# Halves side by side on TensorE and a residual carried by the centre tap, in a fused convolution and attention kernel

**Profile.** How to read it: one execution, slowest core, us unless ns; L and a number is a source line. 1 busy time by engine, 2 the same in 40 slices (tenths; PEclk the granted TensorE clock), 3 DMA queues, 4 the chain that set the end, 5 groups by cost and what they waited for, 6 DMA issues and landing times. The chain is left out here.

```text
span 1325.2 us, 30064 instructions; the slowest of 8 cores (1322.8 to 1325.2 us)
## 1 busy us (share of the span) xinstructions
PE 1211.0 (91%) x11194; PEld 540.0 (41%) x11194; DVE 978.5 (74%) x2061; ACT 907.8 (69%) x1947; POOL 848.6 (64%) x515
## 2 busy tenths in 40 slices
PE   2589999999999999999999999999999987569998
PEld 1234444444444444444444444444444432224443
DVE  5367888888888888888888888888888775226665
ACT  3337877777777777777777777777777764225554
POOL 5126787878787878787878787878787866440000
PEclk9779999999999999999999999999999997579999
DMA  5554444444444444444444444444444210010000
GB/s 148 79 175 120 120 119 120 120 120 120 120 120 120 120 120 120 119 122 120 119 124 120 122 121 120 119 120 122 117 127 119 70 36 1 1 25 26 26 26 25
DMA packets 61400, 132.77 MB, mean 100 GB/s; under 512 B 21624, under 2 KB 41480, under 8 KB 61256
## 3 DMA queue, kind: packets, MB, share of 16 engines
q1 hardware_dynamic: 61256, 130.86, 36.0%
HBM read 80.47 MB, written 16.07 MB: 73 GB/s over the span
## 5 line engine op out<-in xcount | busy, mean ns | idle before, releaser
L405 POOL TENSOR_TENSOR sums<-sums,probs 128x1568 f32<-128x1568 f32 x128 | 457.1, 3571 | 70.6 <-ACT probs L740 61.3
L740 ACT ACTIVATE probs<-bank 128x392 f32<-128x392 f32 x768 | 346.2, 494 | 99.9 <-PE bank L878 89.4
L532 DVE TENSOR_REDUCE part_max<-bank 128x1 f32<-128x448 f32 x672 | 366.0, 615 | 14.2 <-PE bank L857 14.2
L878 PE MATMUL bank<-qs,ks 98*128 98x392 f16 x768 | 224.2, 340 | 8.5 <-DMA qs<-row_parts 4.7
L857 PE MATMUL bank<-ks,qs 96*128 96x448 f16 x672 | 204.8, 359 | 1.7 <-DVE part_max L532 1.2
L818 PE MATMUL bank<-parts,conv_centred 128*64 128x392 f16 x1728 | 185.9, 346 | 3.0 <-DVE xn L475 2.1
L373 POOL TENSOR_TENSOR xh<-xh,mask 128x112 f32<-128x112 f32 x128 | 48.0, 396 | 190.9 <-ACT xh L659 190.9
L893 PE MATMUL bank<-probs,vs 128*32 128x392 f32 x1536 | 161.7, 516 | 2.8 <-ACT probs L740 1.6
L878 PEld LDWEIGHTS bank<-qs,ks 98*128 98x128 f16 x768 | 64.5, 97 | 168.5 <-ACT probs L740 95.2
L1126 ACT ACTIVATE h<-l_bank,parameters 128x392 f32<-128x392 f32 x128 | 79.8, 674 | 75.8 <-PE l_bank L1187 75.8
L381 POOL TENSOR_TENSOR low<-xh,high 128x1008 f16<-128x1008 f32 x64 | 128.7, 2034 | 4.5 <-ACT high L666 1.6
(11 more groups left out here) (181 smaller groups left out, 2047.3 us busy)
## 6 DMA issues: line engine op xcount, KB each, us to landing
xh<-in_x_halo_dram SPq DMA_DIRECT2D x32, 1008.0 KB, 9.6
xr<-in_x_own_dram SPq DMA_DIRECT2D x32, 784.0 KB, 7.7
ks<-key_dram SPq DMA_DIRECT2D x96, 196.0 KB, 3.5
parts<-high SPq DMA_DIRECT2D x64, 261.0 KB, 3.8
parts<-low SPq DMA_DIRECT2D x64, 261.0 KB, 4.9
key_dram<-key_parts SPq DMA_DIRECT2D x128, 98.0 KB, 2.3
qs<-row_parts SPq DMA_DIRECT2D x256, 0.2 KB
out_dram<-fin SPq DMA_DIRECT2D x16, 196.0 KB, 1.9
```

The source lines that it names most:

```text
L405: gp.tensor_tensor(sums[:, par, :], sums[:, par, :], group_of(n, g), ALU.add).then_inc(sum_done, 1)
L532: v.tensor_reduce(part_max[:, b, m:m + 1], x_bank[use.bank][:, 0:MW], AX.X, ALU.max).then_inc(x_freed[use.bank], 1)
L740: s.activation(probs_of(n, k), s_bank[g % SB][rows, 0:T], ACT.Exp, scale=scale).then_inc(p_ready, 1)
L878: done = mm(into[:, 0:T], ks[par][0:KS + 2, key_at(k):key_at(k) + P], queries, start=True, stop=True)
```

**Starting point.**

- time, median of 3 runs: 1336.92 us (1334.67 to 1430.18)
- the profiled execution's own time: 1327.0 us
- its span, slowest core: 1325.2 us (1322.8 to 1325.2 over the cores)
- PE busy: 1211.0 us, 91%
- PE weight load busy: 540.0 us, 41%
- DVE / ACT / POOL busy: 978.5 / 907.8 / 848.6 us
- granted TensorE clock, mean by core: 0.960 to 0.964

**Task.**

```python
x = x + _L0_conv_ref(_gn(x), L0_conv_weight)      # x 32x64x56x56; 3x3, padding 1, weights sign(weight)
t = _to_tokens(x)                                 # 32 x 3136 x 64
t = t + _L1_attn_ref(_ln_t(t), W_q, W_k, W_v, W_o, b_o)
t = t + _L1_ffn_ref(_ln_t(t), ...)
x = _from_tokens(t, x)

def _gn(v, G=32, eps=1e-05):                      # mean and variance over each pair of channels and the image
    return ((g - m) / jnp.sqrt(s + eps)).reshape(v.shape)
def _ln_t(v, eps=1e-05):                          # over the 64 channels of a token
    return (v - m) / jnp.sqrt(s + eps)
def _L1_attn_ref(inputs, W_q, W_k, W_v, W_o, b_o):     # one head, U = 32
    attn = jnp.einsum('bqu,bku->bqk', Q, K) * scale    # Q, K, V = inputs @ W_q, W_k, W_v
    w = jax.nn.softmax(attn, axis=-1)
    out = jnp.einsum('bqk,bku->bqu', w, V)
    return jnp.einsum('bsu,ud->bsd', out, W_o) + b_o + inputs
def _L1_ffn_ref(x, ...):                          # 8 experts, two hidden layers of 64, batch norm and relu
    feat = jnp.mean(x, axis=0)
    w = jax.nn.softmax(feat @ Wr + br, axis=-1)
    ...
    return jnp.einsum('bfed,fe->bfd', y, w)
```

**Modification.** The two halves (even and odd columns) of var_k, var_v, key and value each get one place, so they stand behind each other in PE's list. The convolution's taps are stored in reversed order within a row; where one input column serves the even output by one tap and the odd output by the neighbouring tap, both are one product of 128 weight columns (six a piece), and the rest stay pairs of 64 columns (three a piece). For pieces 1 to 3 the fp32 product of the raw image with the centring matrix is gone: the centring matrix, times the standard deviation of the group, is added to the centre tap in fp16, its rounding rest goes in as one more pair of 64 columns, and the mean is added while DVE moves the piece out of PSUM. DVE gets the step "taps" and three small instructions for each image, the first product of an image one more column; all other places in AT are new too.

```diff
-    "var_k": (-1.2567, -1.2026),
+    "var_k": (-1.3266,),
-    "var_v": (-1.1753, -1.0925),
+    "var_v": (-1.3038,),
-    "key": (-1.1976, -1.1731),
+    "key": (-1.3047,),
-    "value": (-1.0967, -1.0287),
+    "value": (-1.0893,),
+    "taps": (-2.1871,),
-    "row_rest": (-0.4752,),
+    "row_rest": (0.5106,),
...
-        return [(p, dy) for p in range(PIECES) for dy in range(3)]
+        return [(p, part) for p in range(PIECES) for part in range(3)]
...
+WIDE_TAPS = ((0, 1), (0, 2), (2, 1)), ((2, 2), (1, 1), (1, 2))
+
+
+BOTH_HALVES = ("var_k", "var_v", "key", "value")
...
-             for at, args in zip(places, steps_of(kind), strict=True)]
+             for at, args in zip(places * 2 if kind in BOTH_HALVES else places, steps_of(kind), strict=True)]
...
-        block, pair = sb("block", [P, P]), sb("pair", [P, P])
+        block, pair = sb("block", [P, P]), sb("pair", [P, 2, P])
         mask = sb("mask", [P, CHUNKS, 2])
         eps5 = sb("eps5", [P, 1])
         conv_st, conv_centred = sb("conv_st", [P, TAPS, C], F16), sb("conv_centred", [P, TAPS, C], F16)
-        tap_mean, centring = sb("tap_mean", [P, TAPS]), sb("centring", [P, P])
+        tap_mean, centring = sb("tap_mean", [P, TAPS]), sb("centring", [P, C])
+        centre_row, centre_low = sb("centre_row", [P, 2, 3, C], F16), sb("centre_low", [P, 2, C], F16)
+        tap_whole, deviation, centred_mean = sb("tap_whole", [P, C]), sb("deviation", [P, 2]), sb("centred_mean", [P, 2])
...
-        sq2, rstd2 = sb("sq2", [P, T]), sb("rstd2", [P, T])
+        sq2 = sb("sq2", [P, T])
+        rstd2 = sq2
...
-                    wait(sp, residual_ready, PIECES * (n - 1))
+                    wait(sp, residual_ready, PIECES * (n - 2) + 1)
...
+                            v.tensor_copy(centred_mean[:, par:par + 1], x_bank[use.bank][:, 2:3]).then_inc(means_saved, 1)
...
+                            v.reciprocal(deviation[:, par:par + 1], gs[:]).then_inc(deviation_ready, 1)
...
+                        elif kind == "taps":
+
+                            wait(dve, conv_done, PIECES * (n - 1))
+                            if n == 0:
+                                dve.wait_ge(weights_ready, TAPS)
+                                dve.wait_ge(centring_ready, 1)
+                            dve.wait_ge(deviation_ready, n + 1)
+                            v.scalar_tensor_tensor(tap_whole[:], centring[:], deviation[:, par:par + 1], conv_centred[:, TAPS // 2, :], ALU.mult, ALU.add).then_inc(tap_chain, 1)
+                            v.scalar_tensor_tensor(centre_row[:, par, 1, :], centring[:], deviation[:, par:par + 1], conv_centred[:, TAPS // 2, :], ALU.mult, ALU.add).then_inc(tap_chain, 1)
+                            dve.wait_ge(tap_chain, 2 * n + 2)
+                            v.tensor_tensor(centre_low[:, par, :], tap_whole[:], centre_row[:, par, 1, :], ALU.subtract).then_inc(taps_ready, 1)
...
-                                v.tensor_copy(piece(xn, p), c_bank[:, 0:T]).then_inc(residual_ready, 1)
+                                if p == 1:
+                                    dve.wait_ge(means_saved, n + 1)
+                                v.tensor_scalar(piece(xn, p), c_bank[:, 0:T], centred_mean[:, par:par + 1], None, ALU.add).then_inc(residual_ready, 1)
...
-                    v.tensor_copy(conv_st[:, tap, :], turned)
+                    place = tap // 3 * 3 + 2 - tap % 3
+                    v.tensor_copy(conv_st[:, place, :], turned)
...
-                    v.tensor_scalar(conv_centred[:, tap, :], turned, mean, None, ALU.subtract).then_inc(weights_ready, 1)
+                    if tap in (3, 5):
+                        for j in range(2):
+                            v.tensor_scalar(centre_row[:, j, 5 - tap, :], turned, mean, None, ALU.subtract)
+                    v.tensor_scalar(conv_centred[:, place, :], turned, mean, None, ALU.subtract).then_inc(weights_ready, 1)
...
-                v.tensor_tensor(centring[:], ident[:], block[:], ALU.subtract).then_inc(centring_ready, 1)
+                for h in range(2):
+                    rows, cols = slice(h * C, (h + 1) * C), slice(h * C, (h + 1) * C)
+                    last = v.tensor_tensor(centring[rows, :], ident[rows, cols], block[rows, cols], ALU.subtract)
+                last.then_inc(centring_ready, 1)
...
+                            wait(act, x2_ready, n // 2)
...
-                            mm(bank[:, 0:2], pair[:], mv2[:], start=True, stop=True).then_inc(x_filled[use.bank], 1)
+                            mm(bank[:, 0:2], pair[:, 0, :], mv2[:], start=True, stop=True)
+                            mm(bank[:, 2:3], pair[:, 1, :], mv2[:, 0:1], start=True, stop=True).then_inc(x_filled[use.bank], 1)
                         elif kind == "conv":
 
-                            p, dy = a
+                            p, part = a
                             chunks = parts[:, 2 * p * HALO:2 * (p + 1) * HALO, :].rearrange("p (m r) w -> p m r w", m=2)
-                            if dy == 0:
+                            if part == 0:
                                 pe.wait_ge(parts_loaded, 4 * 16 * (n + 1))
                                 wait(pe, residual_ready, PIECES * n + p)
-                            weights = conv_centred if p else conv_st
-                            for dx in range(3):
-                                for j in range(2):
-                                    into = c_bank[j * C:(j + 1) * C, 0:T].rearrange("p (m r w) -> p m r w", m=2, w=QUADS)
-                                    done = mm(into, weights[:, dy * 3 + dx, :], chunks[:, :, dy:dy + CR, column(j + dx)],
-                                              start=dy + dx == 0, stop=p == 0 and dy + dx == 4)
-                            if dy == 2:
+                            taps = conv_centred if p else conv_st
+                            if part < 2:
+                                for dy, shift in WIDE_TAPS[part]:
+                                    row = taps[:, 3 * dy:3 * dy + 3, :]
+                                    if p and dy == 1:
+                                        pe.wait_ge(taps_ready, n + 1)
+                                        row = centre_row[:, par, :, :]
+                                    into = c_bank[:, 0:T].rearrange("p (m r w) -> p m r w", m=2, w=QUADS)
+                                    mm(into, row[:, 2 - shift:4 - shift, :].rearrange("p t o -> p (t o)"), chunks[:, :, dy:dy + CR, column(shift)],
+                                       start=(dy, shift) == WIDE_TAPS[0][0], stop=False)
+                            else:
+                                narrow = [(dy, taps[:, 3 * dy + 2, :], 0, taps[:, 3 * dy, :], 3) for dy in range(3)]
                                 if p:
-
-                                    for j in range(2):
-                                        done = mm(c_bank[j * C:(j + 1) * C, 0:T], centring[:, j * C:(j + 1) * C], piece(xr[:, par, :], p), start=False, stop=True)
+                                    narrow.append((1, centre_low[:, par, :], 1, centre_low[:, par, :], 2))
+                                for place, (dy, even, even_shift, odd, odd_shift) in enumerate(narrow):
+                                    for j, weights, shift in ((0, even, even_shift), (1, odd, odd_shift)):
+                                        into = c_bank[j * C:(j + 1) * C, 0:T].rearrange("p (m r w) -> p m r w", m=2, w=QUADS)
+                                        done = mm(into, weights, chunks[:, :, dy:dy + CR, column(shift)], start=False, stop=place == len(narrow) - 1)
                                 done.then_inc(conv_done, 1)
...
-    return {"ident": ident, "block": block, "pair": pair}
+    return {"ident": ident, "block": block, "pair": np.concatenate([pair, pair @ (ident - block)], axis=1)}
```

More of the change, by code:

```diff
@@ L61 @@
 AT = {
[L62 to L78, removed]
-    "var_k": (-1.2567, -1.2026),
-    "var_v": (-1.1753, -1.0925),
[L81 to L88, removed]
-    "key": (-1.1976, -1.1731),
-    "key_scale": (-1.0656, -1.0222),
@@ L91 @@
-    "key_high": (-1.1395, -1.1048),
-    "key_low": (-0.9882, -0.9636),
-    "key_move": (-1.1408,),
-    "value": (-1.0967, -1.0287),
[L95 to L106, removed]
-    "row_rest": (-0.4752,),
[L108 to L124, removed]
+    "load": (-4.2403,),
+    "stats": (-3.4683, -3.4550, -3.4317, -3.3873),
+    "moments": (-3.3334,),
+    "pair": (-3.2332,),
@@ new lines @@
+    "root": (-3.0808,),
+    "taps": (-2.1871,),
+    "shift": (-3.0704,),
+    "norm": (-3.0643, -3.0454),
+    "mask": (-2.0171, -1.9766),
+    "high": (-3.0266, -3.0089),
+    "low": (-1.9578, -1.9066),
+    "part_move": (-2.7267,),
+    "conv": (-2.2725, -2.2491, -2.2478, -2.2050, -2.0894, -2.0460, -2.0211, -1.9918, -1.9791, -1.9008, -1.8668, -1.7847),
+    "residual": (-2.0823, -2.0242, -1.8973, -1.6093),
+    "mean": (-2.0268,),
+    "centre": (-1.9016,),
+    "square": (-1.9205, -1.9085, -1.7561, -1.7223),
@@ new lines @@
+    "var_own": (-1.7520,),
```

(49 more changed lines are left out.)

**Forecast.** PE was taken to bound the attention phase; 1.8, 0.8 to 1.0 and 0.3 us made about 3.0 us an image, of which 2.7, or 86 us, would come through from 1336 us: 1250, predicted as 1248 us, range 1222 to 1282.

**After the run.** The edit cost 2.7% of the run time.

The kernel with the change took 1373.97 us (median of 4 runs, 1370.87 to 1406.94) against 1336.87 us before on the same chip: 1.0271 times, 95% interval 1.024 to 1.0303. It is slower by 2.7%. On this chip some executions of any kernel are some per cent longer, with a lower clock granted to the cores of a die, as the longest one of each kernel here was; the ratios, and the 1388.45 us of one experiment, leave such executions out.

A forecast was written before the change was run, and what follows sets the result against it.

The forecast's parts named there:

- The step that failed: Attention phase, per image: DVE gets six or seven small instructions, 0.6 us, so busy 27.1 us against PE's 28.4.
- The rival that was named: Attention phase: PE waits for the convolution bank and ACT's probabilities; 32 us an image, 1330 us; within 2% had 0.06.
- The time of an image: Attention phase: 358 score products in 480 us, 24 an image, make 32.2 us, of which PE works 31.4.
- The saving on PE: Attention phase: centring products, halves and wide convolution products together save about 3.0 us an image, 96 us over 32 images.
- the fp32 centring products: Pieces 1 to 3: 0.79 us each, replaced by fp16 products of about 0.2 us; saves 0.6 us a piece, 1.8 us.
- the halves behind each other: var_k's first and value's last half stand alone at about 0.86 us; at 0.4 to 0.45 this saves 0.8 to 1.0.
- the wide convolution products: Convolution on PE: fewer, wider products may give 0.3 us more an image.
- the 2.7 forecast: Attention phase: not all of about 3.0 us comes through; 29.5 us an image, 2.7 less, or 86 us.
- PE bounds the attention phase: Attention phase before the change: PE busy 195.3 of 200 us, DVE 164.7, ACT 156.0, POOL 156.9.

The follow-up runs named there:

- one experiment: All operations of the change in the order of the kernel before, with taps behind the residual of piece 0, against the kernel before: 1388.45 us, 1.0463 times.

**Why the prediction was wrong.**

**The main cause.** The prediction was for 1248 us, the kernel took 1374 us. It is slower because in the new order DVE meets GpSimd: in 28 of the 32 images on the profiled core DVE starts an instruction with two SBUF inputs just as GpSimd's sum of probabilities (3.6 to 3.9 us) begins, and is held until that ends. The key subtraction of 0.56 us took 2.23 us in the mean: of each pair one was short and one took 3.9 us. Behind it stands the residual that frees the only convolution bank, so PE waited 1.67 us and then got a clock of 0.61 and 0.54 for 4 us. With the same change and one step moved (the centre taps built one image ahead, so that nothing with two SBUF inputs is issued while that sum runs) the kernel took 1283 us on another chip, where the kernel before took 1327: 0.9653 times, where the change as made gave 1.0271. Those 6.2 points, about 82 us of 1327, are what taking the hold away gave back, with what hangs on it.

Two estimates from the traces bear this out. An image took 34.1 us with the hold and 31.2 us without it, 2.9 us less, which is 81 us over 28 images; the wait of 1.67 us and the clock (0.96 and 0.95 in the two windows of 200 us, so 4 to 5% of 34.1 us) make 3.0 to 3.4 us. And the move also takes about 0.75 us of tap work out of the stretch ahead of the residual. But with the taps left there and the 3.3 us of the hold gone, the residual would have ended at about 514.2 us instead of 517.55, and PE came for the bank at 516.03, so that those 0.75 us alone would not have made PE wait. Moved just behind the key subtraction, where they were held instead, the taps left the kernel at 1.026 times: the hold was handed on to the first of them (3.57 us instead of 0.28).

**The step that failed: that DVE "would be busy 27.1 us against PE's 28.4".** The sum took the duration of every DVE instruction from the trace before, as if it were a property of the instruction. It was one of the place: before, the pair of key subtractions began 0.74 us ahead of GpSimd's sum and went through.

```profile
526.75 1.04 DVE L501 TENSOR_TENSOR key_parts<-keys,key_parts 128x392 f16<-128x392 f32 x2
```
```profile
527.49 3.69 POOL L405 TENSOR_TENSOR sums<-sums,probs 128x1568 f32<-128x1568 f32 x1 [1.32 <-ACT probs L740]
```

After, three tap instructions stand ahead of the pair (512.05 to 512.79 in one image), its lead is 0.10 us (512.70 against 512.80), and the second subtraction meets the sum. DVE worked 31.0 us an image instead of 27.1.

The Trainium skill, "SBUF — State Buffer", section "SBUF: two separate sides", states that VectorE shares one pair of SBUF ports with GpSimd, that this is an exclusive lock between a GpSimd instruction and a VectorE instruction in a 2-port mode or, where GpSimd's reads SBUF, with two SBUF inputs, and that whoever starts first has it for the whole instruction. The traces agree for two SBUF inputs: tap_whole was held from 505.71 to 509.28 beside a sum that ended at 509.18, the residual with one input in PSUM ran in 0.57 us in the middle of such a sum, and where DVE was 0.18 us first, GpSimd's sum took 4.22 instead of 3.57 us. One row fits less well: there the second subtraction starts at 502.8 us, behind the start of the sum's row (502.48), and still goes through. No run here has a 2-port mode in such a place.

**The rival that was named was too small.** The way to the other side was said to be PE waiting for the convolution bank that DVE must empty, at most 1330 us. The place was right; what would make DVE late was not asked, and neither was the clock. The same value products that took 0.86 us (516.25 to 517.11) without the wait took 1.56 us (519.83 to 521.39) after it.

**The time of an image was misread.** It was taken as 32.2 us from a count of score products in a window; from start to start of one instruction it was 32.8 us. So before the change PE worked 32.0 us of an image and not 31.4, and waited 0.8 us.

**The saving on PE was mis-sized.** Read from start to start in the kernel without the hold, against the kernel before:

- the fp32 centring products: a whole piece went from 2.41 to 1.91 us (518.92 to 520.83), 0.5 us for each of three where 0.6 was forecast: 1.5 us;
- the halves behind each other: var_k 0.82, key and var_v 1.89, value 0.86 us, 3.57 in all, against 4.29 before (0.80, 1.81, 0.86, 0.82): 0.7 us, forecast 0.8 to 1.0. But this is spent again: the last half of value, which the forecast took to stand alone, had the products of the remaining probabilities beside it (528.30 below, with the half from 528.27 to 529.09). In the new order these stand alone and hold PE for 0.77 us (513.93 to 514.70);

```profile
528.30 0.51 PE L896 MATMUL bank<-probs_rest,vs 64*32 64x392 f32 x1
```
```profile
513.93 0.84 PE L939 MATMUL bank<-probs_rest,vs 64*32 64x392 f32 x2
```

- the wide convolution products: no gain. Six take 1.20 us, 0.20 each, as much as a pair of 64 columns took; piece 0, which has nothing else, went from 1.73 to 1.83 us. Forecast 0.3 us of gain;
- not counted: the second product of the group means, 0.2 us.

That is 1.1 us an image and not 3.0 (1.5 + 0.7 - 0.8 - 0.1 - 0.2), and PE's busy time fell by 0.9 us, from 32.0 to 31.1 (199.29 / 200 x 31.2). Of DVE the change added about 1 us (27.9 against 26.7 and 27.0, by 163.00 and 164.74 of 200 us at 32.8 us an image) where 0.6 was forecast: three tap instructions of 0.28, 0.28 and 0.23 us, a copy and a reciprocal, and 0.06 us more on each of three moves from PSUM.

What came through without the hold is 1.6 us an image (32.8 to 31.2) of the 2.7 forecast. Only 0.9 us of it is work that left PE. The other 0.7 us is a wait that the forecast did not look at: before, PE waited 0.74 us in each image (11.1 us in 15) for DVE's fold ahead of the projection, and in the kernel without the hold it does not. So without the hold the change would still have missed the forecast: 0.9653 times the 1337 us that the forecast started from is 1290 us, not 1248.

**What was right.** PE bounds the attention phase as long as nothing is held: in the kernel without the hold it is busy 199.3 of 200 us.

**What stays open.** With all operations of the change in the order of the kernel before, the time was 1.0463 times, and without the hold still 1.0313 times. There PE waits for ACT's rstd_k ahead of a key product (1.3 us an image) and for DVE ahead of the convolution. How much each costs was not isolated.

**What to carry to other kernels.**

Look, for every VectorE instruction with two SBUF inputs, at what GpSimd runs when it is issued. A long GpSimd instruction beside it can be a wait of nearly its whole length (3.3 us of a sum of 3.6), it is written in the trace as a longer instruction and not as idle time, and it moves with a small shift of order (a lead of 0.74 us before, 0.10 after). Such instructions belong where GpSimd is idle, or off the chain to the next engine, or should take one input from PSUM, as the residual that ran 0.57 us beside a sum. And when products are moved, look at what ran beside them on other rows or columns of the array: it has to be paid for in its new place (0.77 us an image here). When a reordered kernel is slower, compare the mean duration of each group before and after first: one that changes though its shape doesn't names the cause.

**What the runs showed of the hardware.**

- The hold depends on who is first by tenths of a microsecond: 0.18 us of lead for DVE made GpSimd wait some 0.65 us (4.22 against 3.57), the other way round DVE waited 3.3 us. Whether GpSimd gets in between two such DVE instructions right behind each other varied: it did with a lead of DVE of 0.10 us, and not with 0.18 us. Why is not shown.
- It is the place that is held: with the tap instructions moved behind the key subtraction, that took 0.56 us again and the first of them went from 278 to 3568 ns.
- One product of 128 weight columns and a pair of 64 columns beside each other take the same 0.20 us for 392 columns of this fp16 data, so joining two taps changed the count of instructions and not the time.
- A wait of 1.67 us of PE was followed by about 4 us in which the granted clock was mostly at the lower level of 1.2 GHz (0.61 and 0.54 in two windows of 2 us).
